# Layer 1's attention scores from three bf16 pieces, in the array mode of the preceding product

### Which function is being tuned?

```
x = layernorm(x + L0_attn(x))            # 8 heads of 128, 2 kv heads, latent 32, causal
x = layernorm(x + L0_ffn(x))             # int8-like quantised 128x128 product
# L1_attn: 16 heads of 8
K, Q, V = split(x @ W_KQV.T)             # to heads, then rope on Q and K
scores = einsum('bhqd,bhkd->bhqk', Q, K) / sqrt(8)
probs = softmax(causal(scores))
x = layernorm(x + einsum('bhqk,bhkd->bhqd', probs, V) @ W_O.T)
x = layernorm(x + gelu(x @ ternary(W1).T + b1) @ ternary(W2).T + b2)
```

### What does the change do?

Rotated keys and queries of a slot are split into three bf16 pieces; six products of pieces (k1q3, k1q2, k1q1, k2q1, k3q1, k2q2) replace the three fp32r ones. A unit now has two heads: 2 x 8 x 6 = 96 rows. An exponential's score bank takes two products of 256 columns in place of one of 512; a maximum still takes one. The pieces go to DRAM (six transfers) and come back in the new row order (three); before, 24 transfers a slot went from SBUF to SBUF. Where the previous array product was a tiled one (a value batch, `WVO`), a layer 1 score product is issued as four products of 32 weight columns each, with `tile_position`; otherwise whole. The negated maxima of layer 1 are split into three bf16 pieces too, three rows in place of two. The scheduler's durations and weights are new; there are about 45 new entries in `EARLY`.

```diff
+PIECES = 3
+K_PIECES, Q_PIECES = (0, 0, 0, 1, 2, 1), (2, 1, 0, 0, 0, 1)
+TERMS = len(K_PIECES)
+HEADS_A_UNIT = 2
+UNIT_ROWS = HEADS_A_UNIT * HD1 * TERMS
+M_ROWS = (SPLIT_ROWS, UNIT_ROWS + PAIRS)
+E_ROWS = (M_ROWS[0] + 2, M_ROWS[1] + PIECES)
...
+SCHED = {
+    "pe": 200, "act": 200, "dve": 200, "pool": 200, "sp": 0, "stay": 0, "to_tiles": 0, "to_whole": 0, "exp": 540, "tile_batch": 120, "max": 75,
+}
...
+def in_tiles(step):
+    return step[0] == "values" or step[:2] == ("round", "WVO")
+def in_tiles_at(order):
+    out = []
+    for step in order:
+        either = step[0] in ("exp", "max") and (E_STEPS if step[0] == "exp" else M_STEPS)[step[1]][0] >= NG0
+        out.append(out[-1] if either else in_tiles(step))
+    return out
...
-        QH, QL, hT, KH, KL = views("QHL", (0, (KV0, T - PAIR * DIRECT), F32R), (KV0 * T, (KV0, T - PAIR * DIRECT), F32R), (0, (FK, PAIRS, P), F32),
-                                   (FK * PAIRS * P, (2, PAIR + P), F32R), (FK * PAIRS * P + 2 * (PAIR + P), (2, PAIR + P), F32R))
-        queries = sb("queries", [E_ROWS[1], PAIRS + 2, KV0 * REP * PAIR], F32R)
+        QH, QL, hT = views("QHL", (0, (KV0, T - PAIR * DIRECT), F32R), (KV0 * (T - PAIR * DIRECT), (KV0, T - PAIR * DIRECT), F32R), (0, (FK, PAIRS, P), F32))
+        kq3 = sb("kq3", [P, 2, PIECES, PAIR + P], BF16)
+        kq_rest = sb("kq_rest", [P, PAIR + P])
+        queries = sb("queries", [E_ROWS[0], PAIRS, KV0 * REP * PAIR], F32R)
+        QZ = sb("QZ", [E_ROWS[1], PAIRS, VUNITS, HEADS_A_UNIT, P], BF16)
...
-        wq3, QHm, QLm = views("QHLm", (0, (KV0, REP, SPLIT_ROWS), F32), (0, (HU, P), F32R), (HU * P, (HU, P), F32R))
-        KF = sb("KF", [E_ROWS[1], UNITS1, T], F32R)
+        wq3 = sb("wq3", [P, KV0, REP, SPLIT_ROWS])
+        KF = sb("KF", [E_ROWS[1], PAIRS, VUNITS, PAIR], BF16)
...
+                elif name == "KW":
+                    sp.wait_ge(piece3, arg + 1)
+                    keys_d, own_d = (x[arg].rearrange("d (b n) -> d b n", b=TERMS) for x in (keys1_d, own1_d))
+                    k3, q3 = kq3[:, arg % 2, :, 0:PAIR], kq3[:, arg % 2, :, PAIR:]
+                    sp.dma_start(keys_d[:, 0:3], k3[:, 0:1].to_broadcast([P, 3, PAIR])).then_inc(kq_out[arg], 16)
+                    sp.dma_start(keys_d[:, 3:6:2], k3[:, 1:2].to_broadcast([P, 2, PAIR])).then_inc(kq_out[arg], 16)
+                    sp.dma_start(keys_d[:, 4:5], k3[:, 2:3]).then_inc(kq_out[arg], 16)
+                    sp.dma_start(own_d[:, 2:5], q3[:, 0:1].to_broadcast([P, 3, P])).then_inc(kq_out[arg], 16)
+                    sp.dma_start(own_d[:, 1:6:4], q3[:, 1:2].to_broadcast([P, 2, P])).then_inc(kq_out[arg], 16)
+                    sp.dma_start(own_d[:, 0:1], q3[:, 2:3]).then_inc(kq_out[arg], 16)
                 elif name == "QS":
-                    s, u = arg
-                    sp.wait_ge(heads_done, s + 1)
-                    rows = slice(BLOCK * u, BLOCK * u + BLOCK)
-                    for b in range(3):
-                        to = slice(BLOCK * b, BLOCK * b + BLOCK)
-                        sp.dma_start(raw(KF[to, u, PAIR * s:PAIR * s + PAIR]), raw((KH, KH, KL)[b][rows, s % 2, 0:PAIR])).then_inc(qk_in[s][u], 16)
-                        sp.dma_start(raw(QZ(to, s)[:, u]), raw((QHm, QLm, QHm)[b][rows, :, :])).then_inc(qk_in[s][u], 16)
+                    sp.wait_ge(kq_out[arg], 16 * 6)
+                    sp.wait_ge(const_done, 2)
+                    keys_d = keys1_d[arg].rearrange("(v r) (b n) -> (r b) v n", v=VUNITS, b=TERMS)
+                    sp.dma_start(KF[0:UNIT_ROWS, arg], keys_d).then_inc(qk_in[arg], 16)
+                    for j in range(HEADS_A_UNIT):
+                        rows = slice(HD1 * TERMS * j, HD1 * TERMS * (j + 1))
+                        own_d = own1_d[arg].rearrange("(v j r) (b n) -> j (r b) v n", v=VUNITS, j=HEADS_A_UNIT, b=TERMS)[j]
+                        sp.dma_start(QZ[rows, arg, :, j, :], own_d).then_inc(qk_in[arg], 16)
...
+            def scores(n, out, weights, moving):
+                if not tiled[n]:
+                    return pe.matmul(out, weights, moving, start=True, stop=True)
+                for t in range(P // BLOCK):
+                    of = slice(BLOCK * t, BLOCK * t + BLOCK)
+                    last = pe.matmul(out[of, :], weights[:, of], moving, start=True, stop=True, tile_position=(0, BLOCK * t))
+                return last
...
-                        if j == 0 and k0 == 0:
-                            pe.wait_ge(qk_in[c][u], 16 * 6)
-                            pe.wait_ge(*((in_rows, 32) if c < 2 else (in_rows2, 16)))
-                        q, k = QZ(slice(0, M_ROWS[1]), c)[:, u, j, :], KF[0:M_ROWS[1], u, k0:k0 + wide]
-                    pe.matmul(ps_s[m % S_RING][:, 0:wide], q, k, start=True, stop=True).then_inc(s_full, 1)
+                        if u == 0 and j == 0 and k0 == 0:
+                            pe.wait_ge(qk_in[c], 16 * 3)
+                            pe.wait_ge(in_rows, 32)
+                        rows, v = slice(0, M_ROWS[1]), HEADS_A_UNIT * u + j // HEADS_A_UNIT
+                        q, k = QZ[rows, c, v, j % HEADS_A_UNIT, :], keys1(rows, v, k0, wide)
+                    scores(n, ps_s[m % S_RING][:, 0:wide], q, k).then_inc(s_full, 1)
...
-                        k, q = KF[:, u, keys], QZ(slice(0, E_ROWS[1]), c)[:, u].rearrange("p j n -> p (j n)")
+                        for h in range(2):
+                            v = HEADS_A_UNIT * u + h
+                            q = QZ[:, c, v].rearrange("p j n -> p (j n)")
+                            last = scores(n, out[:, PAIR * h:PAIR * h + PAIR], KF[:, i // 2, v, P * (i % 2):P * (i % 2) + P], q)
+                        last.then_inc(st_full, 1)
+                        continue
...
+                        else:
+                            rows = PIECES * n * HU
+                            if arg >= NG0 + NB_RING:
+                                act.wait_ge(max_in[arg - NB_RING], 16 * PIECES)
+                            part_of = slice(row_of(arg), row_of(arg) + rows)
+                            copy_out(name, arg, mrow_b[part_of, :], pt[part_of, :].bitcast(BF16)[:, 0:P])
...
-                elif a[0] == "hi":
+                elif a[0] == "p1":
                     s = a[1]
                     act.wait_ge(rot_done, s + 1)
                     if s >= 2:
-                        act.wait_ge(heads_done, s - 1)
-                        for u in range(UNITS1):
-                            act.wait_ge(qk_in[s - 2][u], 16 * 6)
-                    act.activation(KH[:, s % 2, :], krot[:, :], ACT.Copy).then_inc(krot_hi, 1)
+                        act.wait_ge(kq_out[s - 2], 16 * 6)
+                    act.activation(kq3[:, s % 2, 0, :], krot[:, :], ACT.Copy).then_inc(piece1, 1)
+                elif a[0] == "p2":
+                    s = a[1]
+                    act.wait_ge(rest1, s + 1)
+                    act.activation(kq3[:, s % 2, 1, :], kq_rest[:, :], ACT.Copy).then_inc(piece2, 1)
...
+            then(pool.memset(QZ[0:UNIT_ROWS].rearrange("r s v j n -> r (s v j n)").bitcast(F32), 0.0))
...
-                elif kind == "part" and a[0] in ("heads_hi", "heads"):
+                elif kind == "part" and a[0] == "r1":
                     s = a[1]
-                    pool.wait_ge(krot_lo, s + 1)
+                    pool.wait_ge(piece1, s + 1)
                     if s:
-                        for u in range(UNITS1):
-                            pool.wait_ge(qk_in[s - 1][u], 16 * 6)
-                    keep = parts["heads"].unsqueeze(2).to_broadcast([P, HU, P])
-                    dst, src = (QHm, KH) if a[0] == "heads_hi" else (QLm, KL)
-                    then(pool.tensor_tensor(dst[:, :, :], src[:, s % 2, PAIR:].unsqueeze(1).to_broadcast([P, HU, P]), keep, ALU.mult))
-                    if a[0] == "heads":
-                        pool.sem_inc(heads_done, 1)
+                        pool.wait_ge(piece3, s)
+                    pool.tensor_tensor(kq_rest[:, :], krot[:, :], kq3[:, s % 2, 0, :], ALU.subtract).then_inc(rest1, 1)
+                elif kind == "part" and a[0] == "p3":
+                    s = a[1]
+                    pool.wait_ge(piece2, s + 1)
+                    pool.tensor_tensor(kq3[:, s % 2, 2, :], kq_rest[:, :], kq3[:, s % 2, 1, :], ALU.subtract).then_inc(piece3, 1)
...
+                else:
+                    p1, p2, p3 = (nmb[:, k % NB_RING, cols * h:cols * h + cols] for h in range(PIECES))
+                    then(dve.tensor_reduce(p1, mx[:, r, 0:cols, 0:pieces], AX.X, ALU.max, negate=True))
+                    steps[0] += 1
+                    dve.tensor_tensor(p2, nm[:, r, 0:cols], p1, ALU.subtract).then_inc(dve_chain, 1)
+                    then(dve.tensor_tensor(nm_rest[:, 0:cols], nm[:, r, 0:cols], p1, ALU.subtract))
+                    dve.tensor_tensor(p3, nm_rest[:, 0:cols], p2, ALU.subtract).then_inc(batch_done, 1)
...
-                elif name == "lo":
-                    b = arg % 2
-                    dve.wait_ge(krot_hi, arg + 1)
```

(105 more changed lines are left out.)

59 lines of the change are left out of this document (29 added, 30 removed), and 21 rows, old and new, of tables (BONUS, EARLY).

### What does the profiler show before the change?

How to read it: one execution, slowest core, us unless ns; L and a number is a source line. 1 busy time by engine, 2 the same in 40 slices (tenths; PEclk the granted TensorE clock), 3 DMA queues, 4 the chain that set the end, 5 groups by cost and what they waited for, 6 DMA issues and landing times.

```text
span 233.1 us, 5716 instructions; the slowest of 8 cores (230.1 to 233.1 us)
## 1 busy us (share of the span) xinstructions
PE 216.6 (93%) x1993; PEld 132.5 (57%) x1993; DVE 168.0 (72%) x555; ACT 130.8 (56%) x262; POOL 83.0 (36%) x138
## 2 busy tenths in 40 slices
PE   7987899799989999989999999999999999999782
PEld 3465466456547754675575556577556665555541
DVE  0389997667889999999989739998539987110531
ACT  2324547164564674455657545766476777688721
POOL 7200202966944644235224425423631111130331
PEclk9999999799999999999999999999999999999998
DMA  6950049230000002220232032100032200000000
GB/s 158 249 85 7 0 127 285 64 86 4 4 0 0 15 4 68 58 70 17 60 82 68 24 80 61 45 4 3 8 81 66 55 4 2 4 3 0 14 23 11
DMA packets 9931, 11.64 MB, mean 50 GB/s; under 512 B 2466, under 2 KB 7458, under 8 KB 9762
## 3 DMA queue, kind: packets, MB, share of 16 engines
q1 hardware_dynamic: 9808, 11.06, 18.5%
q0 software_dynamic: 96, 0.23, 0.5%
HBM read 4.59 MB, written 0.26 MB: 21 GB/s over the span
## 4 chain that ended last, share of the span: by engine, by line
PE 75%; DVE 8%; issue 6%; SPq 4%; ACT 3%; DMA 1%; POOL 0%; POOLq 0%; DVEq 0%; ACTq 0%
PE ps_s L802 17%; PE ps_st L818 16%; PE ps_acc L765 13%; PE ps_acc L758 9%; SPq L609 4%; PE ps_pt L782 2%; DVE scratch L1264 2%; PE ps_pt L715 2%; PE ps_pt L700 2%; PE ps_st L772 2%; PE ps_pt L719 1%; PE ps_pt L741 1%; PE ps_pt L746 1%; PE ps_pt L657 1%; PE ps_pt L653 1%
## 5 line engine op out<-in xcount | busy, mean ns | idle before, releaser
L857 ACT ACTIVATE probs<-ps_st 128x512 f32<-128x512 f32 x152 | 85.2, 596 | 47.6 <-PE ps_st L818 46.9
L1264 DVE CUSTOM_DVE_ANT_0 scratch<-ps_s,causal 128x256 bf16<-128x256 f32 (+3 forms) x128 | 63.6, 518 | 7.5 <-PE ps_s L802 6.0
L1267 DVE TENSOR_REDUCE mx<-ps_s 128x1 f32<-128x512 f32 x64 | 44.0, 687 | 12.3 <-PE ps_s L802 11.7
L979 POOL TENSOR_SCALAR_AFFINE_SELECT probs<-probs 128x512 f32<-128x512 f32 (+1 forms) x40 | 21.9, 549 | 86.6 <-ACT probs L857 86.1
L802 PE MATMUL ps_s<-KT,queries 96*128 96x512 f32 (+2 forms) x96 | 32.9, 415 | 3.5 <-DVE mx L1264 2.4
L818 PE MATMUL ps_st<-queries,KF 102*128 102x512 f32 x80 | 33.7, 447 | 1.6 <-ACT probs L857 1.5
L802 PE MATMUL ps_s<-KF,queries 100*128 100x512 f32 (+1 forms) x96 | 33.9, 399 | 0.1
L818 PE MATMUL ps_st<-queries,KT 98*128 98x512 f32 x72 | 26.5, 416 | 1.8 <-DMA queries<-mrow 1.8
L758 PE MATMUL ps_acc<-probs,V 128*9 128x128 f32 x640 | 24.8, 274 | 0.4 <-issue 0.3
L802 PEld LDWEIGHTS ps_s<-KT,queries 96*128 96x128 f32 x96 | 16.6, 193 | 13.9 <-DVE mx L1264 5.4
L765 PE MATMUL ps_acc<-probs,V 128*32 128x256 f32 (+1 forms) x320 | 22.7, 376 | 0.0
(11 more groups left out here) (144 smaller groups left out, 287.9 us busy)
## 6 DMA issues: line engine op xcount, KB each, us to landing
queries<-QHLm SPq DMA_DIRECT2D x48, 64.0 KB, 2.0
queries<-QHL SPq DMA_DIRECT2D x24, 64.0 KB, 3.1
KF<-QHL SPq DMA_DIRECT2D x48, 32.0 KB, 1.9
rope<-rope_in SPq DMA_DIRECT2D x1, 1024.0 KB, 8.4
packB<-packB_in SPq DMA_DIRECT2D x1, 965.0 KB, 8.8
xT<-xT_in SPq DMA_DIRECT2D x2, 256.0 KB, 5.1
xr<-xr_in SPq DMA_DIRECT2D x1, 512.0 KB, 13.5
packB<-packB_in SPq DMA_DIRECT2D x1, 512.0 KB, 6.1
```

Source lines behind the costliest of these rows:

```text
L857: act.activation(probs[:, e % PROBS_RING, :], ps_st[e % ST_RING][:, :], ACT.Exp, scale=SCALE[GROUPS[E_STEPS[e][0]][0]]).then_inc(st_free, 1)
L979: return pool.affine_select(out=view, in_=view, compare_op=ALU.is_ge, fill=0.0, base=0, pattern=[[0, heads], [1, P]], channel_multiplier=-1)
L1264: dve.tensor_tensor_reduce(out=scratch[:, m % 2, 0:w], in0=src, in1=(causal0, causal1)[l][:, 512 - w:512], scale=1.0, scalar=LOWEST, op0=A ...
L1267: dve.reduce_max(dst, src, axis=AX.X).then_inc(s_free, 1)
```

### What were the times without the change?

| | us |
|---|---|
| median of three runs | 234.92 |
| profiled execution, slowest core: span | 233.1 |
| cores' spans | 230.1 to 233.1 |
| TensorE busy | 216.6 (93%) |
| VectorE busy | 168.0 (72%) |
| ScalarE busy | 130.8 (56%) |
| GpSimd busy | 83.0 (36%) |
| TensorE in the chain that ended last | 75% of the span |

### Did it help?

Change in run time: -0.6%.

| | before | after |
|---|---|---|
| median of 20 runs each, us | 235.95 | 234.11 |
| ratio to before, 95% interval | | 0.994 [0.9917, 0.9963] |
| profiled execution: slowest core, us | 233.1 | 233.1 |
| profiled execution: median of the eight cores, us | 231.25 | 229.4 |
| TensorE busy on the slowest core, us | 216.6 | 208.6 |

By the ratio the kernel is 0.6% faster, 1.4 us; the two medians differ by 1.8. Some executions of every kernel here show a lower granted clock on some cores and take longer; the ratios go by the others alone. TensorE's busy time became 8.0 us shorter, and its idle time 8.0 us longer on the slowest core.

A forecast was written before the change was run, and what follows sets the result against it. The prediction took TensorE to bound the kernel: 234.9 us, less 6.6 (5 from array mode changes, 1.6 from bf16 loads), plus 1.1 of waiting, gives 229.4 us, range 221.5 to 237.

The forecast's parts named there:

- the term for what comes back as waiting: VectorE and ScalarE, nearly full in some stages, were to give back about 1.1 us of the 6.6 us as waiting.
- TensorE bounds the kernel; what shortens its stream counts nearly in full.: TensorE, busy 216.6 of 233.1 us: a shorter stream from 180 to 200 us counts nearly fully until another engine limits.
- VectorE's 19.30 of 20 us in an earlier stage: VectorE's busy time from 80 to 100 us, given as one ground for about 1.1 us of waiting.
- Other slots' work covers: Layer 1's pieces through DRAM make each slot's keys a few us later; other slots' work was to cover that.
- Counting transfers (24 down to nine): Slot transfers of keys and queries: the way through DRAM replaces 24 a slot with nine; no separate time given.
- A change of array mode costs 0.1 us each way, 0.2 us a value batch.: At layer 1's value batches on TensorE: 25 of 40 losing the mode changes were to save 5 us.
- For 512 columns bf16 brings nothing.: Layer 1's 512-column score products: the weight load is already covered, so bf16 was to save nothing there.
- 1.6 and 5: TensorE savings: 1.6 us from shorter bf16 loads in 32 products of 256 columns, 5 us from fewer array mode changes.
- The new weights: New scheduler weights were to add scatter both ways; no size was given.
- The way to the slower side: Layer 1's split score products not streaming side by side, or held by issue: 11.5 us more, near 241 us; slower: 0.20.

### Why was the prediction wrong?

The prediction said 229.4 us from 234.9, 2.3% faster; the kernel became 0.6% faster, 1.4 us. The direction was right, and TensorE's stream did become shorter by about what was forecast, though for other reasons. The step that failed is the term for what comes back as waiting: it was put at 1.1 us, with nothing for the way of the keys through DRAM.

**The main cause.** TensorE is busy for 8.0 us less (216.6 to 208.6 us on the slowest core; 9.7 us less on the median core), and waiting takes most of it back. First, layer 1's keys and queries now reach the array over DRAM, six transfers out and three back, the second stage waiting for the first. With the reads no longer waiting for the writes (they fetch blank keys, everything else the same) the ratio to the kernel before was 0.978 in place of 0.994, 3.8 us. That figure rests on two executions; on the median core the gain was 2.5 us. Second, TensorE then waits for VectorE in layer 1. With its maxima read over 128 columns only and split into two pieces in place of three, the ratio fell further to 0.966, 3.0 us more, and TensorE was full again, 9.98 of 10 us. This second step takes 27 us of VectorE's work away, most of which the kernel before had too. So it shows where the time was held, but not how much of the 3.0 us the change lost.

**"TensorE bounds the kernel; what shortens its stream counts nearly in full."** This failed. It was read from 20.00 busy us of 20 from 180 to 200 us before. An engine that is full is so until its stream gets shorter. VectorE had 16.31 us in that stage and had 19.66 after. Its work did not grow: from 160 to 200 us it is 28.9 us before and 29.5 after, but less of it falls before 180 us and more behind it. The prediction did name VectorE's 19.30 of 20 us in an earlier stage, and then counted 1.1 us for all waiting without working that number out. The wait of the transpose for VectorE's split maxima alone is 3.7 us after and was absent before.

**"Other slots' work covers" the way through DRAM.** This failed too, and it is the larger part that is shown. The keys of one slot took 11.9 us from the first write to the first product, and the array idled 2.8 us for them on the slowest core. Then its granted clock stood at 0.50, the lower of its two levels (1.2 and 2.4 GHz), until past 142 us. Counting transfers (24 down to nine) said nothing of this: the 24 were independent and a unit could start after its own six, while the nine form two stages for a whole slot.

**A change of array mode costs 0.1 us each way, 0.2 us a value batch.** The size is right, partly by luck. The product ahead of a batch does pay 0.1 us (0.32 us whole, 0.22 in the array mode). The 0.11 us that was read at the product behind it belonged to fp32r, as the next paragraph shows. In its place the batch itself, which was not counted, takes 0.56 us when a whole product follows and 0.44 when a tiled one does. Together that is 0.15 to 0.22 us a batch, for 23 batches where 25 were assumed. The Trainium skill's page "TensorEngine Tiling (Array Packing)" says under Key Properties that a change of the tiling mode drains the array; the longer distances at each change agree with that. But in time it was worth nothing that shows: with every score product whole the changed kernel had a ratio of 0.9947 against 0.994. Only with the key chain cut and VectorE's work reduced did it show, 0.966 against 0.974, and 2.6 us of layer 1's stage.

**"For 512 columns bf16 brings nothing."** Wrong. The first product behind a value batch held the array for 0.34 us in fp32r and for 0.22 in bf16, though both changed the mode. Over some 30 batches with a whole score product behind them that is, as an estimate, 3.6 us that the prediction had put down to the array mode. In all, the changed kernel with every score product whole was already busy for 7.5 us less than the kernel before (median of the cores, 215.7 to 208.2), and the array mode added 2.2 us. The prediction had these as 1.6 and 5, so its sum of 6.6 us came near the measured one by luck. The weight load went from 189 to 96 ns; that this is the mechanism was not tested by itself, and the new orders stand in the 7.5 us as well. The Trainium skill's page "TensorE: Matmul & The Clock Gate", section "Weight-path perf modes — Fast Weight Load (FWL) and DoubleRow", has fast weight load on for 128 weights that are not fp32. But the 32-column loads show 96 ns as well, so the records do not tell that mode from an ordinary bf16 load.

**The new weights** were put down as scatter. With the old ones the ratio was 1.001, with the new ones 0.994, so the kernel is faster only with them. Those are the scheduler's weights, and the gain is in what each engine does when.

**The way to the slower side**, split products that do not stream side by side, did not happen: four products of 512 columns and 32 weights started within 0.22 us, as one whole product does.

### What carries over to other kernels?

When a full engine's stream is made shorter, look in the same stage for the engine that is next (here VectorE at 16 of 20 us) and for the time at which inputs arrive; either can take back what was gained. Count a transfer chain by its stages and by how much work waits for its last one, not by its transfers. When a sum comes out near the measurement, check its terms one by one: here two of them were off in opposite ways. And when a change in an instruction seems to bring nothing, try it again with the suspected limit taken away before dropping it: the array mode was worth nothing that shows in one surrounding and 2.6 us in the other.

### What did the runs show of the hardware?

- A wait of 2.80 us for keys on one core was followed by about 6 us at a granted clock of 0.50. Six other cores waited at most 0.7 to 1.7 us at a time for keys and stayed at 1.00 from 120 to 220 us. The eighth had 0.83 from 160 to 170 us without such a wait for keys; TensorE was busy there for 1.54 and 1.40 us of 2 just before, and the fall stays unexplained. In the kernel with whole products a wait of 2.71 us on core 1 was followed by a fall (0.58 from 134 to 138 us), and one of 2.53 us on core 0 was not. So the slowest core set the time in the changed kernel's profiled execution: 233.1 us where the median core took 229.4.
- A VectorE subtraction of 128x16 that writes bf16 (the last of the split's five operations) took 893 to 903 ns at its longest on all eight cores, and 176 ns once on core 7, with no GpSimd instruction beside it. On core 0 its three executions took 772, 520 and 900 ns. Each began while a GpSimd instruction was running and ended 0.02 to 0.03 us after it (the last: GpSimd from 161.37 to 162.28 us, VectorE from 161.41 to 162.31). Two of these GpSimd instructions are the ones that make the pieces of the keys. The traces show the two together on all cores; no run took the GpSimd instruction away.
- A score product split into four column tiles costs TensorE no more time than the whole one (0.22 us each for 512 columns), although it has four times the records.
